# Convolving the second layer's input unnormalised, with statistics from its own tiles, in a two-layer spectral-convolution kernel

## The diff under test

- Layer 1 convolves xg as it is loaded. The normalisation is linear, so its scale and shift go into the sigmoid (scale rstd, bias by image and channel), into the product (shift added to the convolution) and into Softplus (scale rstd). The copy xn goes.
- The statistics are taken by VectorE from 64 partitions of xg; the 512 KB loads go. GpSimd does their small steps, two groups (8 channels) at a time.
- x1 is laid out for the loads: a partition's 16 blocks are consecutive (8.7 KB), with the wrapped column stored behind each row. Five xg buffers. The last store is split, groups 0 to 1, 2 to 7 and 8 to 31, over two queues.
- Sigmoid and product are done by image (64x256, two each a channel); hs holds image 0 on partitions 0 to 63 and image 1 on 64 to 127. Softplus is one activation of 128x1024 a group.
- At the output a turn is 128 columns, 4 a step instead of 8; one ScalarE eviction a step instead of two; four PSUM buffers instead of two, six residual tiles instead of four.
- The corner convolution goes from VectorE to GpSimd.

The output, as a diff:

```diff
-                for blk in range(RB):
-                    for k in range(KQ):
-                        col = ((e * RB + blk) * B + b) * K + st * KQ + k
-                        last = pe.transpose(pT[n % 2][0:PAIRS, blk, k, :], hs[:, :, col], s["ident"][:, :])
+                for k in range(KQ):
+                    last = pe.transpose(pT[n % ND][:, k, :], hs[:, :, t * K + st * KQ + k], s["ident"][:, :])
...
-                for par in range(2):
-
-                    act.activation(hT[n % 2][par * PAIRS:(par + 1) * PAIRS, :, :, :].rearrange("p k e m -> p e k m"),
-                                   pT[n % 2][0:PAIRS, :, :, par * HR:(par + 1) * HR], ACT.Identity,
-                                   bias=s["bias_o"][0:PAIRS, :], scale=s["scale_o"][0:PAIRS, :]).then_inc(a_done, 1)
+                act.activation(flat(hT[n % ND][:, :, :]), flat(pT[n % ND][:, :, :]), ACT.Identity,
+                               bias=s["bias_o"][:, :], scale=s["scale_o"][:, :]).then_inc(a_done, 1)
```

More of the change, by code:

```diff
@@ L178, in _ @@
             step(v.memset(s["ones_b"][:, :], 1.0))
-            step(v.memset(s["tiny"][:, :], TINY))
+            step(v.memset(s["eps1"][:, :], GN_EPS))
             step(v.memset(s["half"][:, :], 0.5))
@@ L182, in _ @@
             step(v.memset(s["ln_fold"][:, :], float(np.log(FOLD))))
[L183 removed]
+            step(v.memset(s["scale_o"][:, :], 1.0 - 2.0 ** -8))
             step(v.memset(s["bias_o"][:, :], 1e-6 * (1.0 - 2.0 ** -8)))
@@ L489, in _, with n_store @@
                 scale(j)
+NXG = 5
+NTP = 2
+ROW = B * CG * (K + 1)
+EB = BLK + 1
+def x1_store(eng, x1, ot, r, g0, g1, done):
[8 more added lines that the diff above has]
+            eng.dma_start(x1[g, :, r, 1:BLK, :].rearrange("o e n -> e o n"), src).then_inc(done, 16)
+    else:
+        for o in range(OH):
+            h0, e = (o - EDGE, 0) if o >= EDGE else (o - EDGE + OH, 1)
[3 more added lines that the diff above has]
+    rows(H - EDGE, 0, 0, EDGE, g0, g1)
+    rows(0, BLK, EDGE, EDGE, g0, g1)
+def n_store(g0, g1):
+    return 16 * (4 + g1 - g0 if g1 - g0 <= 2 else OH + 2)
 P_STEPS = "fa p nt d fb m1 m2".split()
@@ L563, in x_rows, with outs @@
             return xt[u // B % NXT][:, u % B, :, :]
+        def outs(u):
+            return 2 * u + sum(v // B % 2 == 0 for v in range(u))
         def n_stores(u):
@@ L600, in _ @@
                         load_x(j + NXT)
[L601 to L608, removed]
+                    if kt == 1 and r + 1 < R:
+                        x1_store(sp, x1, ot, r, 0, G, x1_out)
+                    if kt == 1 and r + 1 == R:
+                        x1_store(sp, x1, ot, r, 0, SPLIT[0], x1_in[0])
+                if u == 3:
+                    sp.dma_start(tp[:, :, :, :], taps[0]).then_inc(tp_in[0], 16)
+            sp.wait_ge(x1_out, n_store(0, G) * (R - 1))
         @block.tensor
@@ L942, in layer1 @@
-        cn = sb("cn", [C, CORNER, CORNER, B])
-        acc, c1, c2 = (sb(n, [C, TAPS, TAPS, B]) for n in ("acc", "c1", "c2"))
+        xg = [sb(f"xg{i}", [KIN, BLK, B, CG, K + 1]) for i in range(NXG)]
+        tp = [tp0] + [sb(f"tp{i}", [KIN, CG, 2, 2 * HR]) for i in range(1, NTP)]
+        late_t = sb("late", [P, sum(LATE.values())])
+        s.update(columns(late_t, LATE))
+        zt = [sb(f"zt{i}", [HR, PIX]) for i in range(2)]
+        st = sb("st", [HR, G, B, 2, 6])
+        h1, h2 = (sb(n, [HR, 2 * B, 2]) for n in ("h1", "h2"))
@@ new lines, in layer1 @@
+        ms, vs = (sb(n, [HR, 2 * B]) for n in ("ms", "vs"))
+        dev, em = (sb(n, [HR, 2 * B, 4]) for n in ("dev", "em"))
+        mean, mr, rstd, sd, masked = (sb(n, [P, G, B]) for n in ("mean", "mr", "rstd", "sd", "masked"))
+        rs = sb("rs", [P, G])
+        shift, bias = (sb(n, [P, G, B, CG]) for n in ("shift", "gbias"))
+        sumt = sb("sumt", [P, 2, G, CG])
+        rc, mc, bc = (sb(n, [C, B]) for n in ("rstd_x1c", "mr_x1c", "bias_x1c"))
+        sga = sb("sga", [C, 1])
+        acc, c1, c2 = (sb(n, [C, TAPS, TAPS, B]) for n in ("acc", "c1", "c2"))
@@ new lines, in layer1 @@
+        tail = flat(hs[:, HC:C, :])
+        xc = tail[0:CORNER, 0:B * CORNER * C].rearrange("p (b w c) -> p b w c", b=B, w=CORNER)
+        lo = B * CORNER * C
+        cn = tail[:, lo:lo + CORNER * CORNER * B].rearrange("p (w h b) -> p w h b", w=CORNER, b=B)
+        lo += CORNER * CORNER * B
+        NP = TAPS * TAPS * B
+        prod, part = (tail[:, lo + i * TAPS * NP:lo + (i + 1) * TAPS * NP].rearrange("p (t n) -> p t n", t=TAPS) for i in range(2))
+        assert lo + 2 * TAPS * NP <= (C - HC) * PIX // 2
@@ L994, in small @@
[L994 to L1001, removed]
+        xg_in = [sem(f"xg_in{i}") for i in range(NXG)]
+        conv_done, z_done, bt_done, sp_done = (sem(n) for n in ("conv_done", "z_done", "bt_done", "sp_done"))
+        counted, mean_ps, var_ps, mean_sb, sd_done, r_done, g_st = (
+            sem(n) for n in ("x1_counted", "mean_ps", "var_ps", "mean_sb", "sd_done", "r_done", "g_st"))
@@ new lines, in layer1, with gn @@
+        pe_c, a_c, v_c, g_c = (sem(n) for n in ("pe_corner", "a_corner", "v_corner", "g_corner"))
+        sums_ps, sums_sb, late_in = sem("sums_ps"), sem("sums_sb"), sem("late_in")
+        block = ctx.enter_context(nc.Block())
+        G_STEPS = "h1 ms shift dev sq em d2 h2 vs mr bias r0 r1".split()
+        KG = len(G_STEPS)
+        def gn(n, name):
+            return n * KG + G_STEPS.index(name) + 1
+        counts = {0: ((2, 0), (2, 1)), 1: ((3, 0), (3, 1))}
+        for g in range(4, G):
+            for b in range(B):
+                counts.setdefault(2 * g - 5 + b, ())
+                counts[2 * g - 5 + b] += ((g, b),)
@@ L1003, in _, with counted_to @@
+        order = [(0, 0), (0, 1), (1, 0), (1, 1)] + [x for q in sorted(counts) for x in counts[q]]
+        def counted_to(g):
+            return 2 * (max(i for i, (gg, b) in enumerate(order) if gg <= g) + 1)
+        CORNER_CH = 20
+        G_CORNER = 4
+        GC = 2 * TAPS - 1 + 4
+        soft = {q: tuple(range(q // 2 - 4, q // 2 - 2)) for q in range(8, C // 2, 4)}
+        soft[C // 2 - 2] = (G - 4, G - 3, G - 2)
         @block.sync
         def _(sp):
[L1005 to L1010, removed]
@@ L1035, in _ @@
+            sp.wait_ge(x1_in[1], n_store(SPLIT[0], SPLIT[1]))
+            for g in range(SPLIT[0], NXG):
+                load_x(g)
+            for sm, n in x1n_in:
+                sp.wait_ge(sm, n)
             for b in range(B):
@@ L1150, in _ @@
-            sig(act, PAIRS - 1)
-            for q in range(LAST * NB - 1, PAIRS):
-                logs((q + 1) // NB, (q,))
+            softplus(G - 1)
         @block.vector
@@ L1156, in _ @@
             tts, tsc = v.tensor_tensor, v.scalar_tensor_tensor
-            def count(g):
-                i, loads, _ = xs_use(g)
-                v.wait_ge(xs_in[i], loads * 16)
-                for b in range(B):
-                    v.bn_stats(st[:, b, g, :], xs[i][:, :, b, :]).then_inc(counted, 1)
-            done = [0]
-            def step(name, ins):
-                assert S_STEPS[done[0] % KS] == name
-                ins.then_inc(v_st, 1)
-                done[0] += 1
-                v.wait_ge(v_st, done[0])
@@ L1184, in epsilon @@
[L1184 to L1191 removed]
+            def count(g, b):
+                v.wait_ge(xg_in[g % NXG], (g // NXG + 1) * 32)
+                for i in range(2):
+                    v.bn_stats(st[:, g, b, i, :], view(xg[g % NXG][0:HR, i * BLK // 2, b, 0, 0:1], [ROW, BLK // 2], [K + 1, CG], [1, K])).then_inc(counted, 1)
@@ new lines, in _ @@
+            v.reduce_sum(sga[:, :], s["ga_taps"][:, :], axis=AX.X).then_inc(v_c, 1)
+            v.wait_ge(v_c, 1)
+            for g in range(2):
+                for b in range(B):
+                    count(g, b)
+            for sm, n in x1n_in:
+                v.wait_ge(sm, n)
+            for i, (g0, g1) in enumerate(((0, SPLIT[0]), SPLIT, (SPLIT[1], G))):
+                v.wait_ge(x1_in[i], n_store(g0, g1))
+            for q in range(C // 2):
[6 more added lines that the diff above has]
+                    v.wait_ge(g_st, gn(g // 2, "shift"))
+                    for b in range(B):
+                        v.wait_ge(z_done, B * c + b + 1)
[3 more added lines that the diff above has]
+                for g, b in counts.get(q, ()):
+                    count(g, b)
+                if q == C // 2 - 4:
+                    by_channel()
+                if q == C // 2 - 3:
+                    coefficients(0)
@@ L1322, in output, with rows @@
                     for k, r0, nr, j0 in ((0, 0, EDGE + 1, EDGE), (K - 1, R - EDGE, EDGE, 0)):
-                        if blk // RB == e and k // KQ == st:
-                            found.append((blk % RB, o0, no, i0, k % KQ, r0, nr, j0, b))
+                        if blk == t and k // KQ == st:
+                            found.append((o0, no, i0, k % KQ, r0, nr, j0))
                 corners[t * STEPS + st] = found
+        NS = BLK * STEPS
         fixed = [0]
```

(13 more changed lines are left out.)

478 lines of the change are left out of this document (169 added, 309 removed).

## The program it belongs to

```
x: (16, 128, 128, 128) float32, image, height, width, channel
x = x + L0(gn(x))          # group norm of 32 groups of 4 channels, per image
x = x + L1(gn(x))

L1(v):
    gate_A, gate_B = sigmoid(circular 7x7 depthwise convolutions of v)
    a_t = a_spatial * gate_A          # a_spatial is zero outside a 7x7 patch
    b_t = (B_kernel convolved with v) * gate_B
    # 8 steps of h = (1 - z) h + z (softplus(b_t) + 1e-6), z = sigmoid(a_t); z = 1/2 where a_t = 0
    return h @ W_out + b_out
gn(v): (v - mean) / sqrt(var + 1e-5) over height, width and the 4 channels of the group
```

## The kernel as it stood

| what | value |
|---|---|
| median of the runs | 1254.52 us |
| profiled execution, its span | 1265.04 us, 1263.2 us |
| spans of the cores | 1230.9 to 1263.2 us |
| PE, DVE, ACT, POOL busy | 944.7, 937.9, 855.5, 722.4 us |
| last product of layer 0, first of layer 1's convolution | 796, 836.6 us |
| last store of x1 issued, first load of layer 1 issued | 799.4 to 807.2, 812.3 us |
| a table load of ScalarE | 1283 ns |
| a hT eviction (ACT, 64x512), count | 783 ns, x128 |
| highest mean DMA rate in a stretch (100 to 200 us) | 288 GB/s at a share of 0.91 |
| DMA packets under 2 KB, of all | 98206 of 128367 |

### Profiler output for the unedited kernel

The page is one execution under the profiler, slowest core; times in us unless marked ns, Lnnn a source line. Parts: engine busy times, 40 slices in busy tenths (PEclk is TensorE's granted clock), DMA queues, the critical chain, the costliest instruction groups (busy, mean ns, idle before and its releaser), DMA issues. The chain is left out here.

```text
span 1263.2 us, 12830 instructions; the slowest of 8 cores (1230.9 to 1263.2 us)
## 1 busy us (share of the span) xinstructions
PE 944.7 (75%) x4424; PEld 647.3 (51%) x4424; DVE 937.9 (74%) x1166; ACT 855.5 (68%) x994; POOL 722.4 (57%) x451
## 2 busy tenths in 40 slices
PE   3856042988888788888888885256888799969995
PEld 2534032666566566666666664122433344449995
DVE  2668935999999999999999998034667758953332
ACT  1657842777787778777877783124767678878784
POOL 0255638578778777877787773023434445528544
PEclk9866556799999999999999998668989999989998
DMA  6788893335455364526445330499999997636767
GB/s 187 233 249 281 282 315 92 71 92 158 125 155 138 103 195 122 165 87 191 125 122 163 112 104 34 143 211 234 220 225 234 233 200 175 146 142 226 218 222 260
DMA packets 128367, 220.76 MB, mean 175 GB/s; under 512 B 4996, under 2 KB 98206, under 8 KB 120350
## 3 DMA queue, kind: packets, MB, share of 16 engines
q1 hardware_dynamic: 128302, 219.94, 63.5%
HBM read 147.83 MB, written 72.09 MB: 174 GB/s over the span
## 5 line engine op out<-in xcount | busy, mean ns | idle before, releaser
L1080 PE MATMUL pC<-xn,tp 112*128 112x512 f32 x512 | 237.5, 620 | 34.9 <-DMA tp<-in_taps 33.4
L1286 POOL TENSOR_SCALAR xn<-xg,rstd_x,nmr_x 112x1024 f32<-112x1024 f32 (+1 forms) x128 | 121.3, 967 | 213.4 <-DMA xg<-x 95.8
L1080 PEld LDWEIGHTS pC<-xn,tp 112*128 112x128 f32 x512 | 98.5, 197 | 163.2 <-issue 114.7
L886 POOL TENSOR_TENSOR fa<-fi,stage 128x1024 f32<-128x1024 f32 x32 | 75.5, 2360 | 150.8 <-ACT fi L714 133.7
L618 PE MATMUL pZ<-first,xnT 128*128 128x256 f32 x512 | 138.4, 395 | 0.0
L726 ACT ACTIVATE ot<-pZ 128x1024 f32<-128x1024 f32 x32 | 62.8, 1962 | 108.9 <-PE pZ L633 98.9
L1415 POOL TENSOR_TENSOR x1t<-x1t,b_o 128x512 f32<-128x512 f32 x64 | 80.5, 1294 | 72.9 <-DMA x1t<-x1n 72.9
L1386 ACT ACTIVATE hT<-dT,bias_o,scale_o 64x512 f32<-64x512 f32 x128 | 100.2, 783 | 30.6 <-PE dT L1359 28.8
L618 PEld LDWEIGHTS pZ<-first,xnT 128*128 128x128 f32 x512 | 102.0, 199 | 24.2 <-issue 2.8
L652 PE MATMUL pZ<-av,kept 128*128 128x512 f32 x128 | 71.6, 642 | 52.5 <-ACT fi L714 45.4
L1132 ACT ACTIVATE zt<-pC 64x512 f32<-64x512 f32 x128 | 75.7, 592 | 45.5 <-PE pC L1080 43.2
(11 more groups left out here) (154 smaller groups left out, 2462.8 us busy)
## 6 DMA issues: line engine op xcount, KB each, us to landing
xg<-x SPq DMA_DIRECT2D x32, 896.0 KB, 11.3
stage<-in_x SPq DMA_DIRECT2D x8, 2048.0 KB, 10.9
stage<-in_x SPq DMA_DIRECT2D x16, 1024.0 KB, 7.1
stage<-btabs SPq DMA_DIRECT2D x64, 256.0 KB, 8.2
x<-ot SPq DMA_DIRECT2D x8, 2048.0 KB
x1t<-x1n SPq DMA_DIRECT2D x16, 1024.0 KB, 7.0
out_y<-x1t SPq DMA_DIRECT2D x16, 1024.0 KB, 9.0
xs<-x SPq DMA_DIRECT2D x29, 512.0 KB, 9.4
```

The costliest lines, as they stand in the source:

```text
L886: g.tensor_tensor(w2c(fa[par][:, :]), f, pair(tables[:, 0, :]), ALU.mult).then_inc(p_done, 1)
L1080: last = pe.matmul(pC[c % NPS][:, :], tp[g % NTP][:, cc, dist, :], xn[g % 2][:, cc, :, :, dist:dist + K], start=dist == 0, stop=dist == 1)
L1286: p.tensor_scalar(view(dst[:, 0, 0, b, to:to + 1], [B * (K + 1), BLK], [BLK * B * (K + 1), CG], [1, k1 - k0]), src[:, :, b, :, k0:k1], rst ...
```

## Expected

Layer 1 was taken as DMA-bound and the output as TensorE-bound. Savings of 44 us by the convolution's end and 29 us at the output, layer 0 near nothing, made 73 us: 1180 us, between 1148 and 1216.

## On the chip

The edit cost 4.6% of the run time.

The changed kernel takes 1316.38 us (median, 1298.77 to 1321.07 in 4 runs), the kernel before on the same chip 1254.15 us; the ratio is 1.0456 (95% interval 1.035 to 1.0562). The forecast was 1180 us, between 1148 and 1216.

What follows compares the result with a forecast made beforehand.

Steps and rivals of the forecast that it cites:

- layer 0, 31 units: Layer 0: small copies and more stores are added, at a cost of near nothing; 0 us.
- its end to the first sigmoid: Start of layer 1: products start near 812 us, sigmoids wait for first statistics until about 826 us; -16 us.
- first sigmoid to last product: Layer 1 convolution: 128 channels at 1.9 us make 243 us, ending near 1068 us instead of 1112; -27 us.
- last product to the end: Output stage: DMA ends last, about 122 us with start and end instead of 151; -29 us.
- That DMA bounds the convolution before and leaves its path: Layer 1: DMA share above 1 between 836 and about 1060 us; fewer, longer pieces take DMA off the path.
- 1.9 us a channel, 243 us in all: Layer 1 convolution: pace taken for 128 channels, 243 us where before there were 276.
- The other side: Layer 1: statistics chain over five engines holds eight channels to 23 us; kernel about 1290 us; slower given 0.02.
- 0.41 us for a half-width sigmoid (0.82 for a channel): ScalarE in layer 1: two half-width sigmoids perhaps 0.82 us a channel, 6.6 us for eight channels.
- Sigmoids from some 29 us behind layer 0's end: Start of layer 1: sigmoids wait for the first statistics until about 826 us, with first products near 812 us.
- Layer 0 about unchanged, its added copies and stores put at near nothing: Layer 0: gains small copies and more stores, costing near nothing.
- 29 us less at the output: Output stage: TensorE 90 us, GpSimd 83, DMA 116; DMA ends last, about 122 us instead of 151.

Runs made afterwards that it cites:

- with both causes removed: Changed kernel plus three edits: statistics two pairs of channels earlier with the mean passed on earlier, six sigmoid buffers, second tile for x1's rows; 1214.23 us, ratio 0.9693.

## Afterwards

### Why the prediction was wrong

The change was forecast to save 73 us and cost 62 instead. The main cause is the pace of the convolution: from its first sigmoid to its last product it took 309.2 us instead of 264.9, because every eight channels waited for one ring of small steps, from VectorE's statistics over GpSimd, TensorE, ScalarE and back to VectorE, that takes some 20 us. With the statistics taken two pairs of channels earlier and the mean passed on earlier, the same stretch took 272.7 us; with six buffers for the sigmoids besides, 252.5 us, at 15.8 us for eight channels in the steady part; with those buffers alone it took 305.9 us. The second cause is layer 0, whose 31 units behind the first took 585.8 us instead of 554.2, since ScalarE waited for the stores of x1; with a second tile to fill they took 553.1 us. With both causes removed, and all the rest of the change in place, the kernel took 1214.23 us.

Terms of the forecast against the runs, each as the difference from the kernel before (us; forecast from the profiled core, measured as medians of eight cores):

| term | forecast | changed kernel | with both causes removed |
|---|---|---|---|
| layer 0, 31 units | 0 | +31.6 | 0 |
| its end to the first sigmoid | -16 | +2.8 | +3.1 |
| first sigmoid to last product | -27 | +44.3 | -12.5 |
| last product to the end | -29 | -22.2 | -21.5 |

So with the two causes gone 34 us are still missing to the forecast of 1180: the start of the convolution, its pace and the output all gave less than was counted on.

Point by point:

- **That DMA bounds the convolution before and leaves its path: right.** The share of the DMA engines fell from 1.06 to 0.68. What that is worth shows only with the ring shortened, 252.5 us against the 264.9 before.
- **1.9 us a channel, 243 us in all: wrong, and this is the step that decided.** It took the largest of three engines' loads (ScalarE's 14 to 15 us for eight channels, TensorE's 14) and added a little; the engines' loads were nearly right, the overlap between them was not. The statistics that a period needs were taken late in the one before, and the way from them to the next sigmoid led through TensorE's order, with two channels of convolution ahead of the variance, and through ScalarE's, with two Softplus passes and two table loads ahead of the root. So 9.8 us of VectorE's work and 10.0 us of the chain followed each other (core 4). The other side had been named, with 23 us a period and 1290 us, and was given 2 in 100; by the forecast's own start of the sigmoids at 826 us, 23 us a period would have come to about 1307 us. The ring could have been added up from the order of the waits in the code.
- **0.41 us for a half-width sigmoid (0.82 for a channel): undersized.** It was worked out as a share of the 592 ns for 512 columns. Each alone took 559 ns; four in a row took 2.04 us and eight 3.77 us, or 0.47 to 0.51 us each. Halving the columns does not halve the time, and scale and bias now come from tiles. The Trainium skill, "ScalarE: Activation LUTs", section "What ACT_TABLE_LOAD costs", puts about 93 ns on each per-partition operand. By that page's figures two of them and 256 columns would be an estimated 585 ns, near the 559. VectorE's load was nearly right: two products a channel take 1.0 us, with the statistics 1.6 us instead of the 1.5 counted on.
- **Sigmoids from some 29 us behind layer 0's end: wrong by 12 us, and no gain at all.** The products did start early, 18.1 us behind the start of layer 0's last copy instead of 32.7. But the first sigmoid came 41.2 us behind it, where it was 38.4 us before (medians of the cores). Core 4, after:

```profile
857.76 8.95 SPq L514 DMA_DIRECT2D x<-ot  x8
...
868.83 1.11 SPq L1024 DMA_DIRECT2D xg<-x  x1
...
878.18 2.46 DVE L1165 BATCH_NORM_STATS2 st<-xg 64x6 f32<-64x512 f32 x4 [11.63 <-DMA xg<-x]
...
888.41 3.79 ACT L1140 ACTIVATE zt<-pC,gbias,rstd 64x256 f32<-64x256 f32 x8
```

  The second group's tile was loaded from 868.83 us only, as the large store of the last 24 groups (issued from 857.76 us) stood ahead of it in the queue, and the first pair's statistics ended with it. In the kernel with both causes removed the first sigmoid still comes 41.5 us behind. No run here took this apart.
- **Layer 0 about unchanged, its added copies and stores put at near nothing: wrong by 32 us.** Ten stores in place of three, with one tile to fill, hold ScalarE at a new row: on core 1 it sat idle for 37.0 us ahead of the copy at seven such places, on core 1 before for 2.3 us at one. The added copies themselves cost nothing that is seen, as they are still there in the 553.1 us.
- **29 us less at the output: right in kind, 7 us too much.** From the last product to the end the median core takes 126.8 us instead of 149.0. DMA ends last, as forecast: its share is 1.00, with 280 GB/s in one stretch of 40 us and 314 in the next (the forecast took 288), and it makes 6% of the span in the chain that ended last, TensorE less than 0.5%. It is close, though: with both causes removed the output took 108.1 us, and that chain had 5% of TensorE and 3% of DMA.

The table loads of ScalarE lay in the ring too, two between the mean and the root and one ahead of the sigmoid, at 1.283 us each. The Trainium skill, "ScalarE: Activation LUTs", section "What ACT_TABLE_LOAD costs", gives about 1283 ns for one and some 1380 ns more for a drain at every switch. The load agrees; of a drain behind it the timeline shows nothing (load 979.79 us, 1.28 us long, Softplus at 981.09 us).

### What to carry to other kernels

Where a stage's scale factors are made while it runs, add up the ring they go round, engine by engine in program order, with the wide instructions that stand ahead of the small ones in each queue, and compare it with the busiest engine; the longer one is the pace. Take the statistics a step earlier than they seem to be needed, and try buffers again after that: here six buffers gave next to nothing (2.8 us of 332.6), and 20 us once the statistics came earlier. Count an early start from the first instruction that needs everything, not from the first that can run: here the first product came 14.6 us sooner behind layer 0 and the first sigmoid 2.8 us later. A store that is cut into more pieces needs a look at who waits to overwrite its source.

### What the runs showed of the hardware

A short wait can cost more than its own length, through TensorE's clock. On core 1 before, and with the second tile, the clock stayed at its upper level (2.4 GHz) from 300 to 420 us, a granted clock of 1.00, and TensorE had no idle stretch over 2 us there. After, ScalarE sat idle for 5 us up to 304.78 us, waiting for stores. TensorE was then idle for 3.9 us from 312.2 us on, and the granted clock was 0.50 from 316 to 322 us, the lower level (1.2 GHz), before it came back to 1.00. The same happened again in the next units: TensorE was idle for 3.1, 2.8, 2.8 and 3.3 us, from 333.6, 354.2, 374.6 and 395.0 us on, each time until ScalarE had its next input ready, and behind each the clock was 0.50 for some us:

```profile
336.73 2.07 PE L686 MATMUL pZ<-av,kept 128*128 128x512 f32 x2 [3.09 <-ACT fi L748]
```

Over the five stretches of 20 us from 300 us on the granted clock was 0.88 and four times 0.84, though there was no wait for a store between 305 us and the next new row some 80 us on, and the units took 20.3 to 20.6 us in place of 17.9. That a late TensorE makes ScalarE late, and so makes its own next idle stretch, fits these lines; it is an inference from them, and no run took it apart.

On core 1 the seven waits for stores were 5.3 us each (37.0 us), where the same seven copies have 2.2 us of idle time ahead of them with the second tile: 22 us more. Its 31 units took 42.4 us more (597.0 against 554.6). So about half of the loss on this core is the waits, and the rest came with the units in which the clock fell.

The Trainium skill, "TensorE: Matmul & The Clock Gate", section "HAM oscillation — how this bites in real kernels", describes such a clock that falls anew in each turn of a loop with a DMA wait in each. The trace agrees with the falling anew; here it went on in the turns behind the wait, in which TensorE waited 2.8 to 3.3 us for ScalarE and nothing for DMA.
